# Dense stages by sample, and two heads' scores in turn, in a four-stage transformer tower on one core

## The chip, the cores and the metric

The kernel runs on one core of one Trainium2 chip. The metric is the device time of one execution in microseconds, the median of several runs. The engines are TensorE (PE; its weight loads are PEld), VectorE (DVE), ScalarE (ACT), GpSimd (POOL) and SyncE (SP), which here only issues transfers.

## What is computed

A batch of two images, 64x64 pixels, becomes 2 x 256 tokens of 192 features, and the tokens run through a chain of stages in float32:

- tokens from three patch sizes, then an attention with random features (L0a) and an MLP with three experts (L0f), every token weighted over all three;
- a softmax attention with 12 heads of 16 features (L1a);
- four T5 layers (T0 to T3), each a softmax attention with 12 heads of 64 features and a bias table, then an MLP 192-768-192; T1 and T3 also have eight experts of 192-768-192, two chosen for each token (T1m, T3m);
- a stage L2 with a compressed, decaying linear attention, a gated MLP (L2g), a gated shared MLP (L2s) and eight small gated experts (L2m);
- a stage L3 with a one-head attention (L3a), a 12-head softmax attention (L3b), an MLP (L3f) and four experts (L3m).

```python
def layer(x, wqkv, wo, w1, w2):            # one T5 layer, cut
    q, k, v = split_heads(rms(x) @ wqkv)   # 12 heads of 64
    p = softmax(q @ k.T + bias)            # per sample and head, 256 x 256
    x = x + (p @ v).merge() @ wo
    return x + relu(rms(x) @ w1) @ w2
# T1, T3: x += sum over 8 experts of cw[token, e] * (gelu(rms(x) @ w1e) @ w2e)
```

## The kernel before

All of the stream is in on-chip memory: `h`, `x` and `n` hold 4 tiles of 128 tokens x 192 features (tiles 0 and 1 are sample 0, tiles 2 and 3 sample 1). One program, `tower` (L1789), is run once for each engine by a subclass of `Side`; each engine emits its own instructions in that order, and semaphores with running totals join them. So the order of calls in `tower` is the order of work in every engine's queue, SP's and POOL's too.

**Dense products ("up").** For a product with a normalised input, the input is transposed (`_turn`), and kept as two parts, a rounded high part and the remainder (`xs`); the weights are likewise split by POOL in `split` (L1653) in two instructions, L1661 (high part) and L1663 (remainder), from `raw` to `parts`. `wide` (L698) makes one tile of 128 output features for 512 tokens of five matmuls of 128x512. ACT or DVE move it out of PSUM to `hid`. There are four PSUM banks in turn for it.

**"Down" products.** `products_down` (L762) multiplies `hid` or `ctxT` with the plain weights `wts`: per tile of 128 tokens six chunks (two for gated experts), in float32, of 192 columns; each is two records in the trace. Tiles 0 and 1 go to bank 4, tiles 2 and 3 to bank 5, and only the very first waits for the additions of the product before. DVE adds the result into `x` or `h` (`_add`, L1393).

**Between stages.** `settle` (L352) adds, normalises and transposes by sample: sample 0's normalisation, then sample 1's. `open` (L707) begins the next up product with sample 0's half (128x256 matmuls) for the first four output tiles, and puts sample 1's transposes in the middle of it.

**Experts.** `experts` (L462): up of expert e, then down of expert e-1. After up of expert 0 stands `route`, in which TensorE makes the logits, and DVE and POOL the gates; DVE needs these before its first addition.

**Attention.** `_softmax_heads` (L807 on TensorE) runs over 24 pairs of a sample and a head: scores of head i, transposes of the probabilities of head i-3, and each second turn the products with the values. Scores of a 64-feature head contract over 64 rows; odd and even heads lie in the two halves of the 128 partitions (`scores_of`, L799). Each is issued alone.

**Loads.** There are three slots for plain weights (`wts`), three for raw up weights (`raw`) and two for split ones (`parts`). SP's `_weights` (L1734) waits until the parcel three before is used; its `_unit` (L1727) waits until the split of the unit three before is done. TensorE's `_weights` (L607) waits for the weights where the program names them, which in `experts` is ahead of that expert's up product. POOL's `_unit` (L1649) splits unit u+1 when unit u is taken, and waits there for the use of unit u-1.

Of the kernel before, what the change touches and what calls it, by code (L numbers as in the profile page):

```python
# [18 lines left out]

# [13 lines left out]
P = 128  # L33
D = 192
# [229 lines left out]

class Side:


    def __init__(self, chip):
        self.c, self.sem = chip, chip.sem
        self.total = {n: 0 for n in SEMS}  # L270
        self.parcel = 0
        self.ring = 0
        self.units = 0
        self.halves, self.first_bank = [0, 1], 4
        self.opening = False
        self.used_at = {}
        self.freed = {}
# [31 lines left out]

    def _weights(self, n, views, sem, k):  # L310
        pass

    def unit(self):


        u = self.units
        self.units += 1
        self._unit(u)
        self.raised(split_ready=1)
        n = UNITS[u][1]  # L320
        both = self.c.parts[:, u % SPLIT, 0:4 * n].rearrange("p (s c n) -> p s c n", s=2, c=2)
        return both[:, 0, :, :], both[:, 1, :, :]

    def used(self, name, k=0):

        self.used_at[self.units - 1] = (name, self.total[name] + k)
# [25 lines left out]
    def settle(self, steps, src, scale=None, shift=None, split=True, full=False, add=None, opening=True):  # L352

        norms = [i for i, step in enumerate(steps) if not callable(step)]
        ready = []
        for half in range(2):  # L360
            if add is not None:
                self._add(half, *add)
            for i, step in enumerate(steps):
                if callable(step):
                    self._alone(half, step)
                    continue
                self._spread(half, *step)
                if half == 1 and i == norms[-1]:
                    self._turn(0, ready[0], src, scale, shift, split, full)
                self._normalise(half, *step)  # L370
                self.raised(var_ready=1, rstd_ready=1, norm_ready=1)
            if norms:
                ready.append(("norm_ready", self.total["norm_ready"]))
            elif add is not None:
                ready.append(("down_added", self.total["down_added"] + half + 1))
            else:
                ready.append(("o_copied", self.total["o_copied"]))
        if not norms:
            self._turn(0, ready[0], src, scale, shift, split, full)
        self.opening = opening  # L380
        self._turn(1, ready[1], src, scale, shift, split, full)
        if add is not None:
            self.raised(down_ready=2, down_added=2)
            self.free("down_ready")
            self.halves, self.first_bank = [0, 1], 4
        self.raised(turned=2)
        if split:
            self.raised(hi_ready=4, lo_ready=4)
        if full or not split:
            self.raised(turned_copied=2)  # L390
# [6 lines left out]
    def up(self, dst, func, bias=None, starts=None, keys=None):  # L397

        w = self.unit()
        starts = [P * m for m in range(FCH)] if starts is None else starts
        self._up(w, dst, func, bias, starts, keys)
        self.opening = False
        self.raised(up_ready=len(starts), hid_ready=len(starts))
        self.used("up_ready")
        self.ring += len(starts)
        return w  # L410

    def values(self, width, dst, dh, bias=None, w=None, first=0):


        if w is None:
            w = self.unit()
        per = width // 2 if width > 512 else width
        n = TILES * (width // per)
        self._values(w, width, per, dst, dh, bias, first)
        self.raised(v_ready=n, v_copied=n)  # L420
        self.used("v_ready")
# [5 lines left out]
    def softmax_heads(self, dh, bias, v, w):  # L427
# [7 lines left out]
        self.halves, self.first_bank = [1], 0  # L435
        n = B * H
        self.raised(s_ready=n, max_ready=n, p_ready=n, rden_ready=n, p_scaled=n, pt_ready=n, pt_copied=n,
                    av_ready=n // group, o_copied=n // group)
# [8 lines left out]
    def down(self, srcT, w, kch):  # L447


        self._down(srcT, w, kch)  # L450
# [5 lines left out]
    def add(self, target, mode=None):  # L456

        for half in range(2):
            self._add(half, target, mode)
        self.raised(down_ready=2, down_added=2)  # L460

    def experts(self, n, func, b1=None, target=None, weight=None, route=None):  # L462
# [3 lines left out]
        ws = []  # L466
        for e in range(n + 1):
            if e < n:
                ws.append(self.weights())
                self._up_e(e, self.unit(), func, None if b1 is None else b1 + FCH * e)  # L470
                self.opening = False
                self.raised(up_ready=FCH, hid_ready=FCH)
                self.used("up_ready")
                self.ring += FCH
            if e == 0 and route is not None:
                route()
            if e:
                wd = ws[e - 1][0].rearrange("p (c f) -> p c f", c=FCH)
                self._down_e(e - 1, wd, FCH if e < n else 0)
            if 0 < e < n:  # L480
                self.add(target, weight[:, :, e - 1:e])
                self.freed[self.parcel - 2] = ("down_ready", self.total["down_ready"])

    def gated(self, units, starts, width, wd, route=None):


        n = len(starts)
        for i in range(units):
            self._gated_up(self.unit(), i * n, starts, width, 0)
            self.opening = False  # L490
            self.used("gu_ready", (i + 1) * n)
        n *= units
        self.raised(gu_ready=n, silu_ready=n, hid_ready=n)
        if route is not None:
            route()
        self._down(self.c.hid[:, 0, :, :], wd, n)

    def gated_experts(self, n, target, weight):

        ws = []  # L500
        self._clear_repeats()
        for e in range(n + 1):
            if e < n:
                ws.append(self.weights())
                self._gated_up(self.unit(), 0, [0, HALF], D, 2 * (e % 2), HALF)
                self.used("gu_ready", 2)
                self.raised(gu_ready=2, silu_ready=2, hid_ready=2)
            if e:
                wd = ws[e - 1][0].rearrange("p (c f) -> p c f", c=2)
                self._down_gated(e - 1, wd, 2 if e < n else 0)  # L510
            if 0 < e < n:
                self.add(target, weight[:, :, e - 1:e])
                self.freed[self.parcel - 2] = ("down_ready", self.total["down_ready"])
# [51 lines left out]
    def _turn(self, *a): pass  # L565
    def _turn_latent(self, *a): pass
    def _up(self, *a): pass
    def _values(self, *a): pass
    def _softmax_heads(self, *a): pass
    def _down(self, *a): pass  # L570
    def _up_e(self, *a): pass
    def _down_e(self, *a): pass
    def _down_gated(self, *a): pass
# [25 lines left out]
class TensorSide(Side):  # L599
# [67 lines left out]
    def _turn(self, half, ready, src, scale, shift, split, full):  # L667
        self.second = (ready, src)
        if half == 0 or not self.opening:
# [1474 lines left out]
```

## Time and profile before

| what | value |
|---|---|
| median of 3 runs | 1399.61 us (1399.07 to 1402.36) |
| the profiled execution, own time | 1400.76 us |
| its span | 1398.9 us |
| mean granted TensorE clock | 0.927 |
| PE busy | 1165.7 us (83%), 6498 matmul records |
| DVE, ACT, POOL busy | 618.3, 458.9, 508.0 us |

In the rows below, times at the start of a line are microseconds from the start of the span. A float32 product is two records, a product with the split parts one. A clock of 1.00 is 2.4 GHz and one of 0.50 is 1.2 GHz; values between are means over a stretch.

### The profile page before, as it was taken

Reading aid. Unit: us, or ns where it says so; the run is one execution under the profiler, and the core shown is the slowest. Engines: PE = TensorE matmul, PEld = TensorE weight load, DVE = VectorE, ACT = ScalarE, POOL = GpSimd, SP = SyncE. Lnnn points to the kernel's source line nnn. Section 1 sums busy time; section 2 is a strip of 40 time slices with the busy share of each in tenths; the row PEclk is TensorE's granted clock in tenths of the full one; section 3 lists DMA queues with packets and bytes.
Section 4 is the critical chain, followed back from the end, with each engine's and each line's share of the span. In section 5 each row is a group of like instructions: output and inputs, shape, how many; then the busy total and the mean of one; then the engine's idle time right before and its main releaser. Section 6 shows DMA issues by size and latency. Waiting matters only on the chain. (4 is left out here: it accounts for less than half of the span.)

```text
span 1398.9 us, 17355 instructions
## 1 busy us (share of the span) xinstructions
PE 1165.7 (83%) x6498; PEld 962.4 (69%) x6498; DVE 618.3 (44%) x1556; ACT 458.9 (33%) x1119; POOL 508.0 (36%) x517
## 2 busy tenths in 40 slices
PE   0479596979989899999989989997376799769798
PEld 0367585766776689887677668996265678657688
DVE  0031555847537612115735743013675443558441
ACT  0122215536436432214724732221421111145231
POOL 6620333553344433235425433430402334236230
PEclk9997798989999999999999999998577999889989
DMA  6700412010010112332011012222000013200210
GB/s 163 147 23 0 159 54 79 1 48 37 20 60 1 41 40 80 118 126 85 1 40 40 1 40 78 81 83 99 23 1 18 17 35 119 82 1 1 80 40 12
DMA packets 22737, 76.04 MB, mean 54 GB/s; under 512 B 3166, under 2 KB 8798, under 8 KB 22398
## 3 DMA queue, kind: packets, MB, share of 16 engines
q1 hardware_dynamic: 20732, 70.44, 15.9%
q10 hardware_dynamic: 578, 4.20, 0.7%
q8 instruction: 52, 0.85, 0.3%
q0 software_dynamic: 1344, 0.30, 0.2%
q14 instruction: 31, 0.25, 0.1%
HBM read 71.38 MB, written 3.54 MB: 54 GB/s over the span
## 5 line engine op out<-in xcount | busy, mean ns | idle before, releaser
L605 PE MATMUL bank<-xs,parts 128*128 128x512 f32 (+1 forms) x1800 | 396.1, 378 | 63.2 <-DVE xs L1326 25.5
L605 PEld LDWEIGHTS bank<-xs,parts 128*128 128x128 f32 x1800 | 316.9, 208 | 126.5 <-DVE xs L1326 29.1
L605 PE MATMUL bank<-wts,hid 128*128 128x192 f32 x1568 | 268.1, 331 | 11.9 <-DVE h L1407 4.2
L605 PEld LDWEIGHTS bank<-wts,hid 128*128 128x128 f32 x1568 | 257.4, 191 | 22.4 <-issue 10.4
L1679 POOL TENSOR_SCALAR prob<-prob,rden 128x256 f32<-128x256 f32 x288 | 136.3, 487 | 144.6 <-DVE rden L1368 144.2
L1663 POOL TENSOR_TENSOR parts<-raw,parts 128x1536 fp32r<-128x1536 f32 (+5 forms) x60 | 182.4, 3039 | 5.0
L1669 POOL TENSOR_TENSOR rstd<-ve,neghalfs 128x2 f32<-128x2 f32 x48 | 33.7, 701 | 370.0 <-DVE ve L1284 195.2
L1661 POOL TENSOR_SCALAR parts<-raw 128x1536 fp32r<-128x1536 f32 (+5 forms) x60 | 79.2, 1320 | 240.6 <-PE bank L605 96.1
L1130 ACT ACTIVATE hid<-bank 128x512 f32<-128x512 f32 x120 | 70.5, 599 | 178.3 <-PE bank L605 177.8
L1142 ACT ACTIVATE prob<-spare,nmax 128x256 f32<-128x256 f32 x192 | 96.1, 501 | 77.8 <-DVE nmax L1364 73.7
L605 PE MATMUL bank<-hid 64*128 64x256 f32 (+1 forms) x400 | 107.6, 402 | 3.7 <-ACT hid L1121 3.1
L1362 DVE TENSOR_TENSOR spare<-bank,bias 128x512 f32<-128x512 f32 x96 | 66.0, 687 | 96.0 <-PE bank L605 96.0
L1407 DVE SCALAR_TENSOR_TENSOR x<-bank,cw,x 128x192 f32<-128x192 f32 x64 | 23.8, 413 | 169.1 <-PE bank L605 168.9
L839 PE MATMUL bank<-consts,prob 128*128 128x128 f32 x576 | 91.8, 282 | 1.2 <-POOL prob L1679 1.0
L839 PEld LDWEIGHTS bank<-consts,prob 128*128 128x128 f32 x576 | 64.6, 141 | 37.0 <-issue 27.3
L605 PEld LDWEIGHTS bank<-hid 64*128 64x128 f32 (+1 forms) x400 | 64.5, 186 | 35.2 <-issue 16.1
L605 PE MATMUL bank<-probT,vext 128*64 128x256 f32 (+3 forms) x722 | 71.1, 368 | 2.7 <-DVE probT L1016 1.6
L1079 ACT ACTIVATE xs<-bank,cols 128x256 fp32r<-128x256 f32 x40 | 16.8, 471 | 167.0 <-PE bank L682 167.0
L1364 DVE TENSOR_REDUCE nmax<-spare 128x2 f32<-128x512 f32 x96 | 65.9, 686 | 3.3
L1016 ACT COPY probT<-bank 128x512 f32<-128x512 f32 x96 | 54.2, 565 | 11.3 <-PE bank L839 11.3
L1142 ACT ACTIVATE prob<-bank,nmax 128x256 f32<-128x256 f32 x96 | 44.6, 471 | 24.6 <-DVE nmax L1364 24.6
L1685 POOL TENSOR_TENSOR gexp<-euler,gap 128x32 f32<-128x32 f32 x5 | 27.2, 5439 | 66.2 <-DVE gap L1452 66.2
(233 smaller groups left out, 1357.4 us busy)
## 6 DMA issues: line engine op xcount, KB each, us to landing
raw<-in_T1m_up SPq DMA_DIRECT2D x8, 768.0 KB, 5.3
raw<-in_T3m_up SPq DMA_DIRECT2D x8, 768.0 KB, 5.2
wts<-in_T1m_down SPq DMA_DIRECT2D x8, 576.0 KB, 3.7
wts<-in_T3m_down SPq DMA_DIRECT2D x8, 576.0 KB, 3.7
bias_rows<-reltab SPq DMA_DIRECT2D x1, 3072.0 KB
bias<-bias_rows SPq DMA_DIRECT2D x2, 1536.0 KB, 11.8
raw<-in_T_q SPq DMA_DIRECT2D x4, 768.0 KB, 4.4
raw<-in_T_k SPq DMA_DIRECT2D x4, 768.0 KB, 4.7
```

The source lines that it names most:

```text
L605: return self.pe.matmul(out, lhsT, rhs, start=first, stop=last)
L839: m = self.pe.transpose(c.bank[6 + j % 2][:, kt * SEQ + qt * P:kt * SEQ + qt * P + P], c.prob[:, j % PRING, qt, kt * P:kt * P + P], c.cons ...
L1016: copy(c.probT[:, j % TRING, :, :], c.bank[6 + j % 2][:, :].rearrange("p (k q) -> p k q", k=2)).then_inc(self.sem["pt_copied"], 1)
L1130: self.act.activation(c.hid[:, e % 2, m_, :], c.bank[(self.ring + m_) % 4][:, :], func, **kw).then_inc(self.sem["hid_ready"], 1)
L1142: m = self.act.activation(c.prob[:, i % PRING, qt, :], scores, ACT.Exp, bias=c.nmax[:, i, qt:qt + 1], accum_out=c.rsum[:, i, qt:qt + 1])
L1362: self.v(v.tensor_tensor(c.sbias[:, i % 2, :, :], s, c.bias[:, :, i % H, :], ALU.add))
L1364: v.tensor_reduce(c.nmax[:, i, :], s, AX.X, ALU.max, negate=True).then_inc(self.sem["max_ready"], 1)
L1661: self.pool.tensor_scalar(hi, raw, 1.0, 1.0, ALU.mult, ALU.mult).then_inc(self.sem["half_split"], 1)
L1663: self.pool.tensor_tensor(lo, raw, hi, ALU.subtract).then_inc(self.sem["split_ready"], 1)
L1669: self.pool.tensor_tensor(c.rstd[:, two], c.ve[:, two], c.neghalf[:, two, 0], ALU.pow).then_inc(self.sem["rstd_ready"], 1)
L1679: m = self.pool.tensor_scalar(p, p, c.rden[:, i, qt:qt + 1], 1.0, ALU.mult, ALU.mult)
L1685: self.pool.tensor_tensor(c.gexp[:, :, :], c.euler[:, :, :], c.gap[:, :, :], ALU.pow).then_inc(self.sem["gap_exp"], 1)
```

## The change

Each dense stage is written by sample. `settle`, `open`, `products_up` and `products_down` go; in their place `norm(half)` normalises one sample, `turn` transposes it, `up(w, half)` makes all output tiles for one sample (matmuls of 128x256), and `down(half)` makes and adds one sample's two tiles. A transpose that is waiting is put behind the first tile of the next `down` (or at `turn_at` in an `up`, or where `turn` is called). Up products of experts stay whole (512 tokens).

```diff
+    def _down(self, half, srcT, w, kch, name, behind, waiting):
+        c = self.c
+        for t in range(2):
+            self.pe.wait_ge(self.sem["down_added"], self.at("down_added", t - 1))
+            out, tok = c.bank[4 + t][:, 0:D], slice((2 * half + t) * P, (2 * half + t) * P + P)
+            for k in range(kch):
+                if t == 0 and name == "hid_ready" and not behind:
+                    self.pe.wait_ge(self.sem[name], self.at(name, k + 1 - kch))
...
+                m = self.mm(out, srcT[:, k, tok], w[:, k, :], k == 0, k == kch - 1)
+                if waiting and t == 0 and k == kch - 1:
+                    self._turn(*waiting)
             m.then_inc(self.sem["down_ready"], 1)
```

A single MLP, the experts and the gated MLPs:

```diff
+    def expert(self, func, b1, finish):
...
+        wd = in_chunks(self.weights()[0], FCH)
+        w = self.unit()
+        for half in range(2):
+            bias = None if b1 is None else c.cols[:, b1:b1 + FCH]
+            self.up(w, half, c.hid[:, 0, :, :], func, bias)
+            if half == 1:
+                self.used(w, "up_ready")
+            self.down(half, c.hid[:, 0, :, :], wd, FCH, "hid_ready", c.x)
...
+            finish(half)
+    def experts(self, n, func, b1, target, weight, route, finish):
...
+        for e in range(n):
+            wd.append(in_chunks(self.weights()[0], FCH))
+            w = self.unit()
+            self._up_e(e, w, func, None if b1 is None else b1 + FCH * e)
...
+            self.used(w, "up_ready")
...
+            if e == 0:
+                route()
+            elif e < n - 1:
+                for half in range(2):
+                    down(e - 1, half, FCH)
+                self.free_parcel("down_ready")
+        for half in range(2):
+            down(n - 2, half, FCH)
...
+            down(n - 1, half, 0)
...
+            finish(half)
+    def gated(self, units, starts, width, wd, target, mode, finish, route=None):
...
+        c, ws, n = self.c, [self.unit() for _ in range(units)], len(starts)
+        for half in range(2):
+            for i, w in enumerate(ws):
+                self._gated_up(w, half, i * n, starts, width, 0)
+                if half == 1:
+                    self.used(w, "gu_ready", (i + 1) * n)
...
+            self.down(half, c.hid[:, 0, :, :], wd, n * units, "hid_ready", target, mode, route=route if half == 0 else None)
```

`gated_experts` has the form of `experts` with two chunks. Splitting and raw loads now hang on `used` instead of `unit`, with both kept at the same distance in buffers:

```diff
-    def _unit(self, u):            # POOL
-        if u + 1 < len(UNITS):
-            self.split(u + 1)
+    def _used(self, u):
+        if u + SPLIT < len(UNITS):
+            self.split(u + SPLIT)
...
-    def _unit(self, u):            # SP
+    def _tokens(self):
+        for u in range(SPLIT + RAW):
+            self.load_unit(u)
+
+    def _used(self, u):
+        if u + SPLIT + RAW < len(UNITS):
+            self.load_unit(u + SPLIT + RAW)
+
+    def load_unit(self, u):
         name, n = UNITS[u]
         if u >= RAW:
             self.sp.wait_ge(self.sem["split_ready"], u - RAW + 1)
```

The scores of 64-feature heads are issued in pairs, and within a pair the matmuls of the two heads alternate:

```diff
+    def scores_pair(self, i, bias):
...
+        if i + 1 >= SRING:
+            name = "max_ready" if bias else "p_ready"
+            self.pe.wait_ge(self.sem[name], self.at(name, i + 1 - SRING + 1))
+        for qt in range(2):
+            at = b * SEQ + qt * P
+            for j in range(2):
+                q, k = self.scores_of(DK, h + j)
+                m = self.mm(c.bank[(i + j) % SRING][:, qt * SEQ:qt * SEQ + SEQ], q[:, at:at + P],
+                            k[:, b * SEQ:b * SEQ + SEQ], True, True)
+                if qt == 1:
+                    m.then_inc(self.sem["s_ready"], 1)
```

A T5 layer now reads, cut:

```diff
+        q, k = s.unit(), s.unit()
+        s.up(q, 0, c.hid[:, 0, :, :], ACT.Identity)
+        s.up(k, 0, c.hid[:, 1, :, :], ACT.Identity, turn_at=turn_at)
+        s.up(q, 1, c.hid[:, 0, :, :], ACT.Identity)
+        s.used(q, "up_ready")
+        s.up(k, 1, c.hid[:, 1, :, :], ACT.Identity)
+        s.used(k, "up_ready")
+        wv = s.unit()
+        s.softmax_start(dh, wide_bias)
+        s.values(wv, 0, FF, v, dh)
+        s.values(wv, 1, FF, v, dh)
...
+    wo = in_chunks(s.weights()[0], kch)
+    s.softmax_heads(dh, wide_bias, v, wo)
+    s.used(wv, "v_ready")
+    s.add(0, c.x, None, 0)
...
+    finish(0)
+    s.down(1, s.c.ctxT, wo, kch, "o_copied", s.c.x)
+    s.free("down_ready")
+    finish(1)
```

## Rows read from the trace of the kernel before

**Rows 1.** The page: granted TensorE clock in 40 slices, tenths of full speed.
```profile
PEclk9997798989999999999999999998577999889989
```

**Rows 2.** Timeline, TensorE, heads of layer T0: start, length, engine, line, operation.
```profile
330.39 1.13 PE L605 MATMUL bank<-hid 64*128 64x256 f32 x4
331.45 0.66 PE L839 MATMUL bank<-consts,prob 128*128 128x128 f32 x4
...
334.70 1.13 PE L605 MATMUL bank<-hid 64*128 64x256 f32 x4
```

**Rows 3.** Timeline, TensorE, the first three heads' scores of layer T0.
```profile
308.99 1.96 PE L605 MATMUL bank<-hid 64*128 64x256 f32 x12 [0.78 <-ACT hid L1121]
```

**Rows 4.** Windows: stretch, length, busy of PE, PEld, DVE, ACT, POOL, clock, DMA.
```profile
320.00:360.00 40.00, 40.00 (x222) 24.91 (x222) 29.89 (x67) 29.27 (x95) 17.81 (x38) 1.00 0.01 1
```

**Rows 5.** Timeline, TensorE: an expert's up and down in T1m; sample-wise up.
```profile
545.18 7.30 PE L605 MATMUL bank<-xs,parts 128*128 128x512 f32 x30
552.32 7.96 PE L605 MATMUL bank<-wts,hid 128*128 128x192 f32 x48
559.98 7.30 PE L605 MATMUL bank<-xs,parts 128*128 128x512 f32 x30
...
634.02 2.00 PE L605 MATMUL bank<-xs,parts 128*128 128x256 f32 x14
```

**Rows 6.** Timeline: a last use of a unit on TensorE, and POOL's next split.
```profile
1080.24 1.64 PE L605 MATMUL bank<-xs,parts 128*128 128x256 f32 x12 [0.28 <-DVE xs L1328]
...
1082.04 1.47 POOL L1661 TENSOR_SCALAR parts<-raw 128x1536 fp32r<-128x1536 f32 x1 [3.69 <-PE bank L605]
...
1083.60 3.49 POOL L1663 TENSOR_TENSOR parts<-raw,parts 128x1536 fp32r<-128x1536 f32 x1
```

**Rows 7.** Timeline of SP's queue, then transfers by line: count, size, median to landing.
```profile
313.46 0.33 SPq L1731 DMA_DIRECT2D raw<-in_T_v  x1
313.83 0.43 SPq L1740 DMA_DIRECT2D wts<-in_T_o  x1
...
wts<-in_T1m_down SPq DMA_DIRECT2D x8, 576.0 KB, 3.7
...
wts<-in_T_o SPq DMA_DIRECT2D x4, 576.0 KB, 5.1
...
wts<-in_L2m_down SPq DMA_DIRECT2D x8, 192.0 KB, 2.4
```

**Rows 8.** Timeline, TensorE: up and down of one gated expert in L2m.
```profile
1157.46 4.97 PE L605 MATMUL bank<-xs,parts 128*128 128x512 f32 x20
1162.27 2.76 PE L605 MATMUL bank<-wts,hid 128*128 128x192 f32 x16
```

**Rows 9.** Timeline, TensorE: the same product before and after a wait.
```profile
1131.89 4.95 PE L605 MATMUL bank<-xs,parts 128*128 128x512 f32 x20
...
1140.28 7.61 PE L605 MATMUL bank<-xs,parts 128*128 128x512 f32 x20 [3.45 <-DVE hid L1418]
```

**Rows 10.** Timeline: waits of one dense layer, first and last; DVE's normalisation chain.
```profile
371.25 4.14 PE L605 MATMUL bank<-wts,ctx 128*128 128x192 f32 x24 [0.73 <-DVE ctx L1377]
...
391.84 0.56 DVE L1400 TENSOR_TENSOR x<-x,bank 128x384 f32<-128x384 f32 x1 [8.92 <-PE bank L605]
...
394.61 0.55 DVE L1294 TENSOR_SCALAR n<-x,rstd 128x192 f32<-128x192 f32 x2 [0.89 <-POOL rstd L1669]
...
415.06 1.96 PE L605 MATMUL bank<-hid 64*128 64x256 f32 x12 [0.78 <-ACT hid L1121]
```

**Rows 11.** Timeline, T1m: the logits on TensorE and DVE's first additions.
```profile
513.92 1.85 PE L605 MATMUL bank<-cols,xT 128*128 128x8 f32 x16
...
530.03 1.52 DVE L1407 SCALAR_TENSOR_TENSOR x<-bank,cw,x 128x192 f32<-128x192 f32 x4
```

**Rows 12.** Timeline, TensorE: the first transposes after two chained normalisations (L0).
```profile
146.66 0.69 PE L679 MATMUL bank<-consts,x 128*128 128x128 f32 x2 [6.26 <-DVE x L1296]
```

**Rows 13.** Timeline, ACT: the queries of L1a.
```profile
226.05 8.14 ACT L1112 ACTIVATE hid<-bank,cols,consts 128x512 f32<-128x512 f32 x12 [2.73 <-PE bank L605]
```

More of the change, by code:

```diff
@@ L273, in __init__ @@
         self.units = 0
[L274 to L275 removed]
+        self.waiting = None
         self.used_at = {}
@@ L308, in free, with free_parcel @@
                 self.freed[n] = (name, self.total[name])
+    def free_parcel(self, name):
+        n = next(n for n in range(self.parcel) if n not in self.freed)
+        self.freed[n] = (name, self.total[name])
     def _weights(self, n, views, sem, k):
@@ L350, in bias_tiles @@
         self.raised(bias_loaded=32)
[L352 to L386, printed above, removed]
@@ new lines, in norm @@
+    def norm(self, half, steps, src, scale=None, shift=None, split=True, full=False, ready="norm_ready", behind=0):
+        for step in steps:
+            if callable(step):
+                self._alone(half, step)
+                continue
+            self._spread(half, *step)
+            self._normalise(half, *step)
+            self.raised(var_ready=1, rstd_ready=1, norm_ready=1)
+        assert self.waiting is None
+        self.waiting = half, (ready, self.total[ready] - behind), src, scale, shift, split, full
@@ L462, in experts @@
[L462 to L475, printed above, removed]
-                route()
[L477 to L500, printed above, removed]
-        self._clear_repeats()
[L502 to L513, printed above, removed]
+    def add(self, half, target, mode=None, first_bank=4):
+        self._add(half, target, mode, first_bank)
+        self.raised(down_added=2)
@@ L1341, in _values @@
                 to = dst[:, t, j * heads:j * heads + heads, 0:dh]
-                product = c.bank[4 + i % 4][:, 0:per].rearrange("p (h d) -> p h d", h=heads)
+                at = 4 + (2 * half * (width // per) + i) % 4
+                product = c.bank[at][:, 0:per].rearrange("p (h d) -> p h d", h=heads)
                 if bias is None:
@@ L1853, in tower @@
-    s.settle([rms_norm(c.x, c.n), affine("ln_f", None), layer_norm(c.h, c.x), rms_norm(c.x, c.n)], c.n, c.col("L2_ln"),
-             add=(c.x, last), opening=stop != 5)
-    if stop == 5: return s.store()
-    s.up(c.hid[:, 1, 0:1, :], ACT.Silu, starts=[0])
+    s.experts(3, ACT.Gelu, c.at_col["L0f_b1"].start, c.h, c.cw, route,
+              mlp_finish(s, [layer_norm(c.h, c.x), layer_norm(c.x, c.n)], c.n, c.col("L1_g"), c.col("L1_b")))
+    wo, kch = attention(s, "L1a", DH, c.v32, False, True, c.col("L1_bqk"), "L1_bv", "L1_b2")
@@ L1857, in tower @@
+    w = s.unit()
+    s.up(w, 0, c.hid[:, 1, 0:1, :], ACT.Silu, starts=[0])
+    s.turn()
+    s.up(w, 1, c.hid[:, 1, 0:1, :], ACT.Silu, starts=[0])
     wlat, wp = s.weights()
     s.latent(wlat)
+    s.used(w, "up_ready")
     s.turn_latent(c.ctx, c.hids, c.l2keys)
     s.decayed_heads()
-    s.settle([rms_norm(c.n, c.n)], c.n, c.col("L2_memn"), split=False, opening=False)
-    s.down(c.xT, in_chunks(wp, 2), 2)
-    s.settle([rms_norm(c.x, c.n)], c.n, c.col("L2_ffn"), add=(c.x, True))
+    for half in range(2):
+        s.norm(half, [rms_norm(c.n, c.n)], c.n, c.col("L2_memn"), split=False)
+        s.turn()
@@ L1901, in route @@
         s.bias(c.h, "L3m_b2", c.cw, 4)
-    s.experts(4, ACT.Gelu, c.at_col["L3m_b1"].start, c.h, c.cw, route)
-    s.add(c.h, c.cw[:, :, 3:4])
+    s.experts(4, ACT.Gelu, c.at_col["L3m_b1"].start, c.h, c.cw, route, lambda half: None)
     s.store()
```

486 lines of the change are left out of this document (268 added, 218 removed).

## The prediction, made before the changed kernel ran

> **What bounds the kernel now.** I read the page's shares first, then TensorE's timeline from end to end, then the other engines and SP's queue at each of its gaps. TensorE is busy 83% of the span. The other 17% lie in gaps at stage borders, and after the long ones the clock is down [rows 1], as in the slices of L2 (near 1000 and 1100 us). Inside the T heads and inside the experts TensorE has no gap at all: 40.00 busy of 40 [rows 4], and experts follow each other without a wait [rows 5]. So the time is TensorE's, and it changes where TensorE does less, or gets a new wait.
>
> **Paired scores: a gain.** Two heads take 334.70 - 330.39 = 4.31 us, and one head's four score records 331.45 - 330.39 = 1.06 us [rows 2]. At the start of T0 three heads' scores stand side by side, and 12 records take 1.96 us, not 3 x 1.06 = 3.2 [rows 3]: neighbouring heads, on different halves of the partitions, run beside each other. I take a pair at the price of one head, so 4.31 - 1.06 = 3.25 per pair, 1.63 a head. The next engines: DVE is busy 29.89/40 and ACT 29.27/40 of a head's 2.155 us [rows 4], so 1.61 and 1.58. All three are then nearly full; I take 1.65, 0.5 less. I count 20.5 of a layer's 24 heads (not the filling and the emptying of the loop), so 10.2 us, and 41 over four layers. Ends: 0 (another engine or a chain of latencies binds at today's pace) and 51 (1.06 for each of 48 pairs).
>
> The Trainium skill (TensorEngine Tiling (Array Packing), Performance Considerations) says that tiling speeds up TensorE but not the emptying of PSUM, which may become the bottleneck. By the busy times above DVE and ACT would bind at 1.6; a stricter reading, in which they bind at today's pace, makes this term 0 and the sum 1593 (rival 2).
>
> **Plain weights behind the raw loads: the large loss.** In the new program SP's `_used(u)` loads raw unit u+5, and first waits for the split of unit u+2. POOL starts that split only when TensorE has finished unit u. The next expert's `weights` stands behind it in SP's queue; and TensorE waits for those weights ahead of that expert's up product. Before, that transfer was issued when a down product two experts back was done. The chain now, from the point where up of expert e ends on TensorE and its next instruction would issue: 0.33 to the start of the split (POOL starts 0.16 after the modelled end 1081.88, and issue runs ahead of the modelled end by about 0.17) and 5.05 for the split [rows 6]; 0.05 to SP, 0.37 for the raw issue, and 5.1 until plain weights issued behind a raw load have landed [rows 7]; together 10.9. What covers it is down of expert e-1, 559.98 - 552.32 = 7.66 [rows 5]. So 3.2 us of wait per expert, for six of the eight; lower end 1.8 (3.7 to landing [rows 7]). Queued behind the waiting instruction is all of TensorE's work, and ACT and DVE wait for that. For expert 1 the cover is only the 1.85 of the router [rows 11]: 9.0. For expert 0 it is one sample's down, about 4.1: 6.8. T1m and T3m: 2 x (6.8 + 9.0 + 6 x 3.2) = 70. L0f: 9.0 + 3.2, less two old waits of 2.2: 10. L2m: split half as large, 2.7, and landing 2.4 to 3.0 [rows 7], chain 6.3 against a down of 2.46 [rows 8], so 3.85 x 6 + 6.3 = 29 (the tile-by-tile waits for DVE, 0.8 each, lie inside it). L3m: the last units load nothing, so none. Sum 109, from 70 to 125. The same order costs T layers a little: T_f's weights about 1.5 and T_o's 1.8, below.
>
> **The clock after these waits.** The same 20 matmuls take 4.95 us warm, and 7.61 after a wait of 3.45 [rows 9]: the clock fell to its lower level and gave 2.65 us away. There are about 25 of the new waits (8 in each of T1m and T3m, 2 in L0f, 7 in L2m), of about that length or longer. Waits of 0.7 leave it up [rows 10]: of the length in question there is one case. I take 0.6 of them: 40 us; ends 0 and 66.
>
> **Dense layers by sample.** Products: 128x512 costs (552.32 - 545.18)/30 = 0.238, 128x256 about (2.00 - 0.33)/13 = 0.128 [rows 5], so a tile done in two halves costs 1.28 instead of 1.19. Four of six tiles were in halves at each border already; some 10 more per T layer: +0.9 each. Waits of a layer: eleven, 6.5 us in all, from 371.25 to 415.06 [rows 10]. DVE's chain from the sum to the normalised tile is 395.16 - 391.84 = 3.3 [rows 10]. New: border out of the heads 0.73, then sample 0's transposes wait behind only one tile (2.0 us) of that chain: 1.9; T_f's weights 1.5 (split of the next q ends near 373, plus 5.9); inside the MLP and into q, k 5.9 to 6.5 us of products cover each chain: 0; remainder after the transposes in k 0.7; hid 0.6; T_o's weights 1.8. Together 7.2. So +1.6 a layer, +6; three cold borders (near 285, 490, 825 us) get warm, -8. Net -2, from -15 to +10.
>
> **Waits for gates.** From the logits' end (515.7) to DVE's first addition (530.0) are 14.3 us [rows 11]. Down now needs the first sample's additions before its second. In T1m and L0f the new weight wait gives DVE that time, no extra. In L3m there is no weight wait: +4. In L2s, sample 1's gate products stand behind the whole chain in DVE's queue, and TensorE has only 2.6 us of work (two of four bank pairs): without a split beside it the chain is some 12, so 9.6 of wait instead of 3.45 [rows 9]: +6. Sum +10 (0 to 25).
>
> **Other borders.** After two or more chained normalisations nothing of the next up can begin between the two samples: L0 to L0f (chain behind a wait of 6.26 [rows 12]) +3.4, L0a +1.3, L3f to L3m +8 (its bias is now added after both downs). Ends of experts, where sample 0's chain is covered by one tile instead of two: +1 each for three, +2.5 for T3m to L2. L2g to L2s: both slots are held until sample 1's up, so the split of the second L2s unit and then its down weights come late, 10.5 against 8: +2.5; L2m's first weights +2. Together +23, from 5 to 40. Keyed attentions (L1a, L3b): 12 ACT instructions of 128x512 in 8.14 [rows 13] become 24 of 128x256 of at least 0.45: +3 each; their o weights +2 each, L3f's +2: +12 (0 to 20).
>
> **Sum.** -41 + 109 + 40 - 2 + 10 + 23 + 12 = +151. The profiled execution took 1400.8 (span 1398.9 and 1.9 around it; the runs' median is 1399.6), so about 1552.
>
> **Rivals.**
> 1. *The clock stays up.* The new waits are broken by enough work on both sides. For it: the short waits of [rows 10] cost no clock. Against: [rows 9]. 1552 - 40 = 1512.
> 2. *The heads gain nothing.* DVE, ACT and TensorE all near 1.6 leave no slack, and a chain through them binds. For it: the three busy shares. Against: each head's stages run several heads ahead. 1552 + 41 = 1593.
> 3. *The weights are not late.* The mechanism is the landing time of the next expert's plain weights in SP's queue: if split, issue and landing fit in the 7.66 of one down, TensorE never waits. It decides at a chain of 7.66. For it: DVE, POOL and the transfers are idle enough. Against: the split alone is 5.05, and leaves 2.3 for a transfer that never took less than 3.7 here. Then 109, 40 and some 12 of the small weight waits go: 1552 - 161 = 1391, faster.
> 4. *The pairs do not run beside each other* in the loop, where transposes stand between them; then the change is rival 2 in time.
>
> **Chances.** My forecast 0.60; rival 1 0.20; rivals 2 and 4 0.13; rival 3 0.05; otherwise 0.02. The low end is rival 1 with the shorter landing, 1512 - 37 = 1475; the high end rival 2 with the upper waits, 1610. A measurement can tell about 0.3% (4 us). Faster 0.05 (rival 3), same 0.02, slower 0.93.
>
> **What would show each step.** In the new profile: in T1m the gap ahead of each 30-matmul up product, released by a DMA of wts, about 3 us, and 9 at the second expert; an expert's period of 18 or more instead of 14.8; the same product at 7.3 or near 11 us long, for the clock; L2m's period near 11.2 instead of 7.3; two heads in 3.3 instead of 4.31 us; SP's queue waiting on POOL's remainder line, with the wts transfer right behind a raw one. I am wrong if no up product waits for wts, or if two heads still take over 4 us.

## The result, and the profile after

The changed kernel takes 1553.6 us (median of 4 runs, 1552.3 to 1556.1), the kernel before 1399.5 beside it: ratio 1.110, 95% interval 1.108 to 1.112. The forecast was 1552. The sum was right; several of its terms were not, and the experiments say which.

The page of the changed kernel. First the busy times, then the granted clock in 40 slices (tenths), two of the costliest groups (busy, mean ns | idle before, mostly released by) and the transfers (count, size, median us to landing):

```profile
span 1550.5 us, 18162 instructions
PE 1154.7 (74%) x6758; PEld 970.1 (63%) x6758; DVE 593.1 (38%) x1596; ACT 483.4 (31%) x1248; POOL 508.2 (33%) x517
...
PEclk9997598999999799999999889985778798979789
...
L647 PE MATMUL bank<-xs,parts 128*128 128x256 f32 (+1 forms) x2060 | 411.1, 363 | 170.5 <-DMA wts<-in_T1m_down 35.6
L647 PE MATMUL bank<-hid 64*128 64x256 f32 (+1 forms) x400 | 60.9, 416 | 7.7 <-POOL parts L1707 7.1
...
raw<-in_T1m_up SPq DMA_DIRECT2D x8, 768.0 KB, 4.4
wts<-in_T1m_down SPq DMA_DIRECT2D x8, 576.0 KB, 5.4
```

TensorE's busy share fell from 83% to 74%. TensorE stands idle for 170.5 us ahead of the up products, and the largest single part of that, 35.6 us, is ended by a plain weight transfer. The clock is below nine tenths in 16 slices instead of 11 [rows 1], 12 of them in the second half. The waits of TensorE (engine, tile, line, released by: us in all, times, longest) name the same thing three times, once for each long row of experts:

```profile
PE bank L647 <- DMA wts<-in_T1m_down: 35.6, 8, 9.2
PE bank L647 <- DMA wts<-in_L2m_down: 30.9, 8, 6.5
PE bank L647 <- DMA wts<-in_T3m_down: 29.1, 7, 9.2
```

In TensorE's timeline (start, length, operation, [idle before and its end]) this is one gap an expert. First T1m, then the same in L2m:

```profile
518.15 8.61 PE L647 MATMUL bank<-xs,parts 128*128 128x512 f32 x30 [7.22 <-DMA wts<-in_T1m_down]
...
537.61 9.08 PE L647 MATMUL bank<-xs,parts 128*128 128x512 f32 x30 [9.16 <-DMA wts<-in_T1m_down]
...
557.83 8.81 PE L647 MATMUL bank<-xs,parts 128*128 128x512 f32 x30 [3.35 <-DMA wts<-in_T1m_down]
...
577.39 7.27 PE L647 MATMUL bank<-xs,parts 128*128 128x512 f32 x30 [2.94 <-DMA wts<-in_T1m_down]
584.50 7.96 PE L647 MATMUL bank<-wts,hid 128*128 128x192 f32 x48
595.60 8.80 PE L647 MATMUL bank<-xs,parts 128*128 128x512 f32 x30 [3.14 <-DMA wts<-in_T1m_down]
...
1243.62 6.48 PE L647 MATMUL bank<-xs,parts 128*128 128x512 f32 x20 [3.02 <-DMA wts<-in_L2m_down]
...
1256.43 4.93 PE L647 MATMUL bank<-xs,parts 128*128 128x512 f32 x20 [2.90 <-DMA wts<-in_L2m_down]
```

These lines answer [rows 5] and [rows 8], where no up product waited and an expert followed the last after 14.8 us (T1m) and 7.3 (L2m). Now it is 18.2 to 20.2 and 11.4 to 15.3. For T1m the predicted waits were 6.8 (first expert), 9.0 (second) and 3.2 (later ones); the gaps are 7.2, 9.2 and 2.9 to 3.5. The up products behind the first two take 8.6 and 9.1 us instead of 7.3, and four of the six behind the later ones 8.8. SP's queue shows where the transfer stands, in the same expert, and the summary of SP's waits what SP stands for:

```profile
571.83 0.33 SPq L1784 DMA_DIRECT2D raw<-in_T1m_up  x1
572.20 0.43 SPq L1793 DMA_DIRECT2D wts<-in_T1m_down  x1
```

```profile
SPq L1784 <- POOL parts L1707: 1342.5, 57, 81.3
```

The weights for the product at 577.39 leave at 572.20, right behind a raw load, and that raw load left when POOL had split a unit (566.81 to 571.81 us in POOL's timeline). They land about 5 us later. Before, such a transfer took 3.7 us [rows 7], and SP issued it ahead of the raw load (530.70 and 531.07 us in its timeline).

The heads gained. Two periods of the loop in T0:

```profile
357.89 1.13 PE L647 MATMUL bank<-hid 64*128 64x256 f32 x8
358.96 0.66 PE L866 MATMUL bank<-consts,prob 128*128 128x128 f32 x4
359.54 1.08 PE L647 MATMUL bank<-probT,vext 128*64 128x256 f32 x8
360.56 0.66 PE L866 MATMUL bank<-consts,prob 128*128 128x128 f32 x4
361.14 1.13 PE L647 MATMUL bank<-hid 64*128 64x256 f32 x8
```

Eight score records take the 1.13 us that four took [rows 2], and two heads take 361.14 - 357.89 = 3.25 us instead of 4.31. TensorE has no gap; the windows view of eight such periods (stretch, length, busy of PE, PEld, DVE, ACT and POOL, clock) shows how near the next engines are, 94% for VectorE:

```profile
357.90:383.80 25.90, 25.90 (x193) 16.14 (x193) 24.41 (x56) 23.79 (x81) 14.47 (x31) 1.00 0.01 2
```

Where the 151 us lie, from the first up product of each stage to that of the next, in one profiled execution of each kernel (e1, e5, e2 and e10 are the experiments below; L0 is all up to L1a's first product; a product that begins on one sample counts from there). A stage that no edit touched can differ by up to 4.2 us between two traces, as start and L0 do before and in e2:

| Stage | before | after | e1 | e5 | e2 | e10 |
|---|---|---|---|---|---|---|
| start and L0 | 213.6 | 240.7 | 231.1 | 222.9 | 217.8 | 212.3 |
| L1a | 74.2 | 79.0 | 72.7 | 73.2 | 73.4 | 72.3 |
| T0 | 109.2 | 97.0 | 95.0 | 95.6 | 99.8 | 95.6 |
| T1, heads | 85.7 | 77.4 | 77.4 | 78.2 | 75.9 | 77.5 |
| T1, dense part | 24.0 | 24.0 | 16.6 | 16.4 | 25.0 | 16.5 |
| T1m | 123.0 | 162.6 | 131.9 | 122.8 | 123.0 | 122.8 |
| T2 | 106.3 | 94.9 | 94.0 | 94.2 | 96.5 | 95.2 |
| T3, heads | 85.8 | 77.7 | 77.4 | 77.5 | 76.0 | 77.3 |
| T3, dense part | 24.0 | 23.6 | 16.6 | 16.5 | 24.2 | 16.5 |
| T3m | 130.3 | 160.9 | 138.8 | 132.2 | 130.3 | 126.7 |
| L2 attention | 97.4 | 105.2 | 105.8 | 106.3 | 95.3 | 105.7 |
| L2g, L2s | 58.2 | 75.8 | 69.9 | 69.8 | 58.0 | 69.9 |
| L2m | 70.0 | 110.2 | 70.5 | 65.0 | 68.4 | 64.3 |
| L3a, L3b | 97.2 | 105.6 | 96.3 | 96.2 | 99.4 | 99.2 |
| L3f, L3m to the end | 99.8 | 115.9 | 112.8 | 104.9 | 99.8 | 103.0 |

### The profile page after: what moved, and what is told of

Its sections match the earlier page's. It is cut to its first block and busy times, and to the rows that moved or that the text cites. A ratio compares the mean times of both kernels' runs of the same rounds, so it can differ in the third digit from the quotient of the medians.

```text
span 1550.5 us, 18162 instructions
## 1 busy us (share of the span) xinstructions
PE 1154.7 (74%) x6758; PEld 970.1 (63%) x6758; DVE 593.1 (38%) x1596; ACT 483.4 (31%) x1248; POOL 508.2 (33%) x517
## 5 line engine op out<-in xcount | busy, mean ns | idle before, releaser
L647 PE MATMUL bank<-xs,parts 128*128 128x256 f32 (+1 forms) x2060 | 411.1, 363 | 170.5 <-DMA wts<-in_T1m_down 35.6
L647 PEld LDWEIGHTS bank<-xs,parts 128*128 128x128 f32 x2060 | 345.2, 214 | 231.9 <-issue 48.8
L647 PE MATMUL bank<-wts,hid 128*128 128x192 f32 x1568 | 275.7, 333 | 14.8 <-DVE h L1443 13.7
L1159 ACT ACTIVATE hid<-bank 128x512 f32<-128x512 f32 x96 | 57.4, 598 | 241.9 <-PE bank L647 241.9
L1147 ACT ACTIVATE hid<-bank 128x256 f32<-128x256 f32 x158 | 60.7, 384 | 77.1 <-PE bank L647 77.0
L647 PE MATMUL bank<-hid 64*128 64x256 f32 (+1 forms) x400 | 60.9, 416 | 7.7 <-POOL parts L1707 7.1
L647 PE MATMUL bank<-ctx,hid 128*128 128x256 f32 x192 | 53.7, 408 | 10.3 <-DMA wts<-in_L3b_o 5.2
L716 PE MATMUL bank<-consts,n 128*128 128x128 f32 x60 | 15.5, 348 | 60.0 <-DVE n L1330 38.7
```

Source lines behind the costliest of these rows:

```text
L647: return self.pe.matmul(out, lhsT, rhs, start=first, stop=last)
L1147: m = self.act.activation(out, bank, func, **kw)
L1159: self.act.activation(c.hid[:, e % 2, m_, :], c.bank[(self.ring + m_) % 4][:, :], func, **kw).then_inc(self.sem["hid_ready"], 1)
```

## The experiments

Medians of all runs; the ratio is to the kernel before on the same chip.

| Kernel | us | ratio, 95% interval |
|---|---|---|
| e1: raw loads put back | 1413.9 | 1.010 (1.008 to 1.012) |
| e2: before, with pairs alone | 1364.7 | 0.973 (0.970 to 0.976) |
| e3: changed, without pairs | 1596.5 | 1.139 (1.137 to 1.142) |
| e4: changed, TensorE waits later | 1413.6 | 1.009 (1.007 to 1.011) |
| e5: e1 with two banks by turns | 1374.2 | 0.981 (0.979 to 0.984) |
| e6: changed, with those banks alone | 1549.1 | 1.107 (1.104 to 1.110) |
| e7: e5 with the borders mended | 1353.4 | 0.967 (0.964 to 0.969) |
| e8: changed, waits filled with products | 1543.2 | 1.102 (1.099 to 1.104) |
| e9: e7, L2s's transposes in their place | 1358.3 | 0.970 (0.969 to 0.972) |
| e10: e9, L2g's ups together | 1356.3 | 0.969 (0.967 to 0.971) |
| e12: e10 without pairs | 1395.6 | 0.996 (0.994 to 0.998) |
| e13: e10, memsets later | 1348.9 | 0.962 (0.960 to 0.965) |

### Are the weights late, and is that all? (e1, e4)

```diff
     def _tokens(self):            # SP, e1
-        for u in range(SPLIT + RAW):
-            self.load_unit(u)
+        self.load_unit(0)
 
-    def _used(self, u):
-        if u + SPLIT + RAW < len(UNITS):
-            self.load_unit(u + SPLIT + RAW)
+    def _unit(self, u):
+        if u + 1 < len(UNITS):
+            self.load_unit(u + 1)
```

> The changed kernel with SyncE's raw loads hung on the taking of a unit again, one unit ahead (the load of unit u+1 is issued where unit u is taken), so that no load of plain weights stands behind a raw load whose copy is still to be split. Nothing else is changed. Theory A (the plain weights come late because they are queued behind those raw loads): the waits for T1m_down (35.6 us), L2m_down (30.9) and T3m_down (29.1) and the smaller ones of L0f, T_o, L1a_o, L3b_o, L3f and L2s (some 40 together) go, and with them the expert products at the lower clock, about 29 us: 1380 to 1400 us, T1m's period back to 14.8 us. Rival B (the up and down products by sample themselves take the time, and the weights are only what arrives last): TensorE then waits for something else in the same places, 1500 us or more. Rival C (the transfers are slow because raw and plain weights move together): a landing still takes 5 us, and the waits shrink but stay, 1430 to 1480.

e4 leaves SP's queue alone and moves TensorE's wait behind the up product:

```diff
     def _weights(self, n, views, sem, k):        # PE, e4
-        self.pe.wait_ge(self.sem[sem], self.at(sem, k))
+        self.due.append((sem, self.at(sem, k)))
...
     def _down(self, half, srcT, w, kch, name, behind, waiting):
+        self.arrived(1 if behind else 0)        # waits for all that is due, but for the next expert's
```

> The changed kernel with its loads in their new order, but TensorE waits for plain weights ahead of the first product that reads them instead of ahead of the up products of the same expert. Theory A: a chain of about 11 us behind the end of the last up is then hidden by the downs (7.5 us) and the next up (7.3 us), no wait is left in the experts, and the time is that of the kernel with the raw loads put back, 1380 to 1400 us. Rival C (the loads themselves are slow or are held up longer and longer): each expert still waits, now ahead of its down, above 1450. Rival B (the by-sample work itself): 1500 or more.

1413.9 and 1413.6: two mends that have only this wait in common give the same 140 us. In e1 SP issues the weights ahead of the raw load again:

```profile
540.38 0.33 SPq L1792 DMA_DIRECT2D wts<-in_T1m_down  x1
540.75 0.43 SPq L1783 DMA_DIRECT2D raw<-in_T1m_up  x1
```

No product of either kernel waits for plain weights any more, and the period of T1m is 14.8 us from the third expert on. Rivals B and C are out: by-sample products do not hide behind the weights, and the transfers are not slow (in e4 they still land 5.3 us after their issue, and nobody waits). But both kernels stay 14 to 34 us above the 1380 to 1400 expected, and above the kernel before by 14. Something else was there. In e1's timeline of TensorE it stands in T1m's first down:

```profile
500.05 1.84 PE L647 MATMUL bank<-cols,xT 128*128 128x8 f32 x16
501.75 7.25 PE L647 MATMUL bank<-xs,parts 128*128 128x512 f32 x30
508.84 4.06 PE L647 MATMUL bank<-wts,hid 128*128 128x192 f32 x24
518.58 6.97 PE L647 MATMUL bank<-wts,hid 128*128 128x192 f32 x24 [5.68 <-DVE x L1443]
525.26 7.30 PE L647 MATMUL bank<-xs,parts 128*128 128x512 f32 x30
```

Sample 0's down fills banks 4 and 5, one tile in each. Sample 1's needs them empty, and VectorE can add sample 0's only when it has the gates, at 518.1 us: they come from the logits, which are done at 501.9. The gap is 5.7, and the 24 products behind it take 6.97 us instead of 4.06, at the lower clock, so the third up begins 8.7 us late.

### A wait that was covered (e5, e6)

```diff
     def _down(self, half, srcT, w, kch, name, behind, waiting, own):      # PE
         for t in range(2):
-            self.pe.wait_ge(self.sem["down_added"], self.at("down_added", t - 1))
-            out, tok = c.bank[4 + t][:, 0:D], slice((2 * half + t) * P, (2 * half + t) * P + P)
+            if own:                                # the down of a weighted expert
+                self.pe.wait_ge(self.sem["down_added"], self.at("down_added", -2 if self.was_own else 0))
+                out = c.bank[4 + self.own_bank][:, t * D:t * D + D]
...
```

(`own_bank` changes between 0 and 1 with each such down; VectorE reads there, behind both tiles.) e5 has this and e1's order, e6 has it alone.

> The kernel with the raw loads put back (e1) and one thing more: a weighted expert's down keeps a sample in one bank, and the samples take banks 4 and 5 in turn, as in the kernel before, so that the second sample's products need not wait until the gates have let the first sample's be added. Theory A2 (what is left of the loss in e1 is mostly this wait, which the late weights had covered in the changed kernel): the gap of 5.7 us inside the first down of T1m with the slow product behind it (8.7 us together) goes, the same in T3m, 11 in L0f, 10 in L3m and 0.8 an expert in L2m, some 44 us: 1365 to 1378 us. Rival (the products by sample are dearer in themselves, or the norms at the borders take the time): 1405 to 1414, the wait only moves ahead of the next down.

> The changed kernel with the banks alone, its loads left late. If the waits for the gates lie under the waits for the weights, the 44 us of e5 don't come: only L3m, whose weights are early in the changed kernel too (a gap of 7.3 us), gains its 8 to 10 us, 1541 to 1548 us. If the two waits add up, 1505 to 1515.

e5: 1374.2, 39.7 us under e1. The gap is gone in its timeline, T1m is back at 122.8 us:

```profile
495.06 7.25 PE L650 MATMUL bank<-xs,parts 128*128 128x512 f32 x30
502.15 7.96 PE L650 MATMUL bank<-wts,hid 128*128 128x192 f32 x48
509.81 7.30 PE L650 MATMUL bank<-xs,parts 128*128 128x512 f32 x30
```

e6: 1549.1, only 4.5 under the changed kernel, less than the 8 to 10 expected (its runs lie 8.5 apart). L3m, whose weights are early, lost its gap of 7.3 us; L2m's waits for weights grew from 30.9 to 35.7. The same edit is worth 40 us with the weights on time and 4.5 with them late: in the changed kernel the two waits run side by side. Read the other way, the late order of the loads costs e6 - e5 = 175 us where no wait for gates stands behind it, and 140 where those waits take its place.

### The clock (e8)

```diff
     def experts(...):
         for e in range(n):
+            if n == 8:
+                self._fill({0: 26, 1: 34}.get(e, 12))
             wd.append(in_chunks(self.weights()[0], FCH))
...
+    def _fill(self, n):                            # PE
+        self.split_rows()
+        for i in range(n):
+            self.mm(self.c.bank[7][:, :], self.c.xs[:, 0, 0:P], self.c.xs[:, 0, :], i == 0, i == n - 1)
```

> The changed kernel with products that nobody reads (128x512, into bank 7) ahead of TensorE's wait for the plain weights in T1m and T3m: 26 and 34 at the first two experts, 12 at each later one, which is a little less than the waits of 7.2, 9.2 and 3 us. The loads stay as late as they are. If the slow up products (8.6 to 9.1 us instead of 7.3 in about half of the experts) come from TensorE's standing still ahead of them, they go back to 7.3: some 9 us in T1m and 6 in T3m, 1535 to 1543 us, a granted clock a little above 0.89. If the lower clock has another cause, or the cold part costs nothing because the weights' chain starts later by the same amount, 1550 to 1556.

```profile
569.25 3.06 PE L650 MATMUL bank<-xs 128*128 128x512 f32 x12
572.62 7.26 PE L650 MATMUL bank<-xs,parts 128*128 128x512 f32 x30 [0.31 <-DMA wts<-in_T1m_down]
579.72 7.96 PE L650 MATMUL bank<-wts,hid 128*128 128x192 f32 x48
587.39 3.06 PE L650 MATMUL bank<-xs 128*128 128x512 f32 x12
590.86 7.26 PE L650 MATMUL bank<-xs,parts 128*128 128x512 f32 x30 [0.41 <-DMA wts<-in_T1m_down]
```

Every up product of T1m and T3m is back at 7.2 to 7.3 us though its weights come no sooner, and the kernel is 10.4 us faster by doing more work; the granted clock is 0.908 instead of 0.889. In the changed kernel's trace the slow ones are 9.3 us over (T1m) and 6.8 (T3m). T1m gained 9.1 of its 9.3. T3m gained little, because the last experts there waited only 2.4 us or not at all, and the 12 products are longer than that.

### The pairs (e2, e3, e12)

e2 is the kernel before with `scores_pair` and the two lines that call it; e3 and e12 take those lines out of the changed kernel and of e10.

> The kernel before with nothing but the alternating scores of two heads in the four T layers. If pairs save what the trace of the changed kernel shows (3.25 us for two heads instead of 4.31), it is 24 heads by 0.53 us by 4 layers, 51 us: 1345 to 1352 us. If they save what was taken in the prediction, 1.65 us for a head, 41 us: 1358. Rival (the saving in the changed kernel comes from the work by sample around the heads): within 10 us of the kernel before, 1390 to 1400.

> The changed kernel with each head's scores by themselves again; the rest is kept. If the two parts of the change are independent, it is slower by the same 51 us, 1600 to 1606 us, and the experts' waits stay as they are. If pairs only save time that would otherwise hide the late loads of the layer behind the heads, the loss is smaller, 1570 to 1590.

> e10 with each head's scores by themselves: the work by sample alone, with loads, banks and borders mended. If pairs are worth in it what they are worth in the changed kernel (42.9 us from e3), 1399 us, no different from the kernel before: then the mended first half of the change gains nothing worth having by itself. If the work by sample saves what e10 stands under pairs alone (8.5 us), 1390 to 1396.

Pairs save 35.5 us alone (1400.2 to 1364.7), 42.9 in the changed kernel, 39.3 in e10. The period is 3.25 us in e2 as well:

```profile
330.13 1.13 PE L605 MATMUL bank<-hid 64*128 64x256 f32 x8
331.20 0.66 PE L859 MATMUL bank<-consts,prob 128*128 128x128 f32 x4
331.78 1.08 PE L605 MATMUL bank<-probT,vext 128*64 128x256 f32 x8
332.80 0.66 PE L859 MATMUL bank<-consts,prob 128*128 128x128 f32 x4
333.38 1.14 PE L605 MATMUL bank<-hid 64*128 64x256 f32 x8
```

By stages e2 gains 9.4, 9.8, 9.8 and 9.8 us in the four layers, not the 12.7 that 24 heads by 0.53 would give: the first pairs and the last don't run at that pace. So the 51 expected of e2 and e3 was wrong, and the 41 of the prediction near. And e12: the work by sample, with its loads, banks and borders mended, is 0.4% faster than before (interval 0.2 to 0.6); nearly all of what e10 gains is the pairs.

### The borders (e7, e9, e10, e13)

In the changed kernel sample 0's transposes stand inside sample 1's first down. Behind three norms they are not ready, and the rest of the downs stands behind them. Changed kernel, T3m to L2:

```profile
1029.94 0.69 PE L716 MATMUL bank<-consts,n 128*128 128x128 f32 x2 [7.95 <-DVE n L1330]
...
1031.28 6.94 PE L647 MATMUL bank<-wts,hid 128*128 128x192 f32 x36
...
1051.78 0.69 PE L716 MATMUL bank<-consts,n 128*128 128x128 f32 x2 [12.98 <-DVE n L1330]
```

```diff
     def down(...):
+        late = self.waiting and self.long          # more than one norm ahead of the transposes
+        self._down(half, srcT, w, kch, name, behind, None if late else self.waiting, own)
...
         self.add(half, target, mode, own=own)
+        if late and not hold:                      # hold: one more expert's down follows
+            self.turn()
...
     # experts(), e == 0 (L0f, L3m), and L0a in the same way:
+                self.up(w, 0, c.hid[:, 0, :, :], func, bias)
+                self.turn()
+                self.up(w, 1, c.hid[:, 0, :, :], func, bias)
...
     # gated(), L2s in e9, L2g too in e10:
+        ups(0)
+        self.turn()
+        ups(1)
+        if route is not None:
+            route()
```

> e5 with the borders mended: behind more than one norm the transposes of sample 0 stand behind all of sample 1's downs instead of inside the first of them; the first up of L0a, L0f and L3m runs sample 0 while sample 1 is still normalised; the shared experts' gates (L2s) come behind the ups of both samples. Expected: 8 us at T3m to L2a, 4 each at L0a, L0f and L3m, 6 in L2s, 1 or 2 in L1a, some 27 us under e5: 1338 to 1350 us, faster than pairs alone (1364.7). Rival (VectorE's chain of norms is the bound at these borders and only the place of the wait changes): within 8 us of e5.

> e7 with the transposes of sample 1 put between the two samples' ups of the shared experts (L2s), where e7 left them behind both: in e7 the ups and the router of L2s read sample 1's rows of the layer before. The same number of instructions, so within 3 us of e7: 1350 to 1357 us, under pairs alone (1364.7) by some 11.

> e9 with L2g's ups of both samples ahead of the first down too. If the gap of 6.2 us ahead of sample 1's second unit (its products wait for VectorE's multiplications, which stand behind sample 0's norm in VectorE's queue) is all that the order costs, it goes and nothing takes its place: 5 to 8 us under e9, 1343 to 1350. If sample 0's norm is then what TensorE waits for instead, within 2 us of e9.

e7 leaves out the turn of sample 1 ahead of the shared experts' ups, which then read rows of the layer before; it took 1353.4. e9 has that turn in its place and took 1358.3, 16 under e5 where 27 were expected of e7. By stages (e5 against e10 in the table) L0 gave 11, T3m 5.5, L3f with L3m 2, and L3a with L3b took 3 more, which was not traced. L2g and L2s gave nothing: with both samples' ups first, TensorE stands 5.1 us for the gates inside the shared experts' down instead of 7.6 ahead of an up, and waits for transposes and norms come in. e10 is 2.0 us under e9, within their intervals, where 5 to 8 were expected: the gap of 6.2 us in L2g is gone, and TensorE stands 4.4 us for sample 0's norm instead. In that norm two of VectorE's operations take 1.62 and 2.33 us beside a split; the same ones take 0.56 and 0.17 for sample 1.

Behind T3m TensorE still waits 11.5 us for sample 1's transposes, and VectorE's and POOL's timelines of e10 show why:

```profile
920.62 0.70 POOL L1740 TENSOR_TENSOR rstd<-ve,neghalfs 128x2 f32<-128x2 f32 x1 [2.18 <-DVE ve L1346]
921.27 2.66 POOL L1763 MEMSET ctx<- 128x3072 f32 x1
923.87 1.38 POOL L1764 MEMSET vext<- 128x1536 f32 x1
```

```profile
914.74 0.55 DVE L1356 TENSOR_SCALAR n<-x,rstd 128x192 f32<-128x192 f32 x2 [0.88 <-POOL rstd L1740]
...
921.36 4.23 DVE L1356 TENSOR_SCALAR n<-x,rstd 128x192 f32<-128x192 f32 x2 [0.88 <-POOL rstd L1740]
```

The same operation takes 0.55 us alone and 4.23 beside the memsets; it began 0.09 after the first and ended 0.3 after the second.

```diff
     def _latent(self, w):                          # POOL, e13
         self.pool.wait_ge(self.sem["down_ready"], self.at("down_ready"))
+        self.pool.wait_ge(self.sem["norm_ready"], self.at("norm_ready"))
         self.pool.memset(c.ctx[:, :, :], 0.0)
```

> e10 with one wait more on GpSimd: it clears the tiles of L2's attention (two memsets, 4 us) only when VectorE has written the last normalised rows ahead of L2. In e10, as in the changed kernel, VectorE's last operation of that norm takes 4.2 us beside these memsets, where the same operation takes 0.55 elsewhere. If the memsets hold it up, it is back at about 0.6, TensorE's transposes start 3.6 us sooner, and the time is 3 us under e10, 1351 to 1354, if L2's own chain doesn't wait for the cleared tiles. If the operation is slow for another reason, it stays at 4.2 and the time at 1356.

```profile
917.87 0.55 DVE L1356 TENSOR_SCALAR n<-x,rstd 128x192 f32<-128x192 f32 x2 [0.87 <-POOL rstd L1740]
```

0.55 again, TensorE's wait there is 7.8 instead of 11.5, and the time is 1348.9, 7 us under e10 where 3 were expected (their intervals do not meet). About half of the 7 is this operation; the rest was not traced to a place. This is the fastest kernel of the study, 3.8% under the kernel before.

## Why the prediction was right, and where it was not

The time was 1553.6 for 1552, and the likeliest case, with the late weights as its main term, is what happened. That it came so near is luck, as several terms missed and cancelled. Point by point:

- **Pairs, -41.** Measured -42.9 in the changed kernel (e3) and -35.5 alone (e2). The period is 3.25, not the 3.3 I allowed for VectorE and ScalarE: they are 94% and 92% busy, but TensorE still binds. Rival 2 is out. The Trainium skill (TensorEngine Tiling (Array Packing), Performance Considerations) warns that emptying PSUM may become the bottleneck; here VectorE came within 6% of it.
- **Late weights, +109.** Right in mechanism and place, and near in size. T1m 35.6, T3m 29.1, L2m 30.9, L0f 9.4 + 3.2: together 108.2 us. To set this against the term, 2.2 for two old waits of L0f come off, and the 2.5 ahead of L2m's first expert, which the prediction has under the borders: 103.5 for 109. T3m has less because its last four experts waited 1.7, 2.4, 2.4 us and not at all. The chain held: the split, an issue of a raw load, and a landing of 5.4.
- **The clock, +40: about 10 too much.** The up products behind the gaps are 9.3 + 6.8 us over in T1m and T3m, 3.6 in L0f, and 10.7 in L2m, in sum 30. The term took 2.65 us for 0.6 of the gaps, from the one case of [rows 9], a wait of 3.45. The share was near, 17 of 25 products, but each of these lost 1.8 us on average, and 1.5 behind waits of 2.9 to 3.5. The size of the single loss is what the term had wrong. e8 shows that standing still is the cause. So rival 1 is out.
- **Dense layers by sample, -2: 14 too little gain.** T0 to T3 with their dense parts, without the 14.2 us of waits ahead of T1m and T3m, took 54.5 us less; e2 puts 38.8 of it on the pairs, which leaves -16. Most of it lies where T1 and T3 pass through their dense part: 16.4 to 16.6 us in e1 and e5, 24 before. The waits for T_f's and T_o's weights, 1.5 and 1.8 a layer in the sum, came to 0.4 at most and to 2.2 in T0, 1.1 or less in T1 to T3.
- **Gates, +10.** L3m has the wait (7.3 us for 4), L2s waits 7.5 for the 9.6. That T1m and L0f would show none was right, for the reason given: the weight wait lies over it. I did not price what lies under it: 40 us (e5). This is where rival 3 was mis-sized. It said 1391 if the weights were on time; e1 puts them on time and takes 1413.9.
- **Other borders, +23, and keyed attentions, +12: too small.** From L2's first product to L2m's it is 25 us more, where 2.5 + 2.5 + 2 and 6 of the gates, 13, stood. The terms left out the memset beside the norm (3.7) and VectorE's multiplications for sample 1 behind sample 0's norm (6.2, in which VectorE's scaling takes 5.03 us beside a split instead of 0.67), and L2s's weights cost 6.0, not 2.5. They also left out the downs queued behind a turn that isn't ready, a wait of 8 just ahead of L2; mending it gave 5.5. L0 has some 13 us besides weights and clock, where 5.7 stood, though two traces of the same work lie 4.2 apart there. L1a and L3b with L3f's weights have 13 for 12 (the o weights 5 us each and L3f's 3.5, not 2 each). L3f and L3m together have 16 for 12 (8, the gates 4). The gates, borders and keyed attentions together came to some 72 us, where 45 stood.

So the main term carried the sum, and it came within 2 us by luck: the weights, the clock and the dense layers were 5, 10 and 14 us too pessimistic, and the gates and borders some 27 too optimistic.

## What to carry to other kernels

A queue that runs ahead must not hold an item that waits late in front of one that is needed soon: one late raw load ahead of each expert's plain weights cost 140 us here, and either another order of two issues or a later wait on the consumer's side mended it. A wait that lies under a longer one shows in no profile; before removing the longer one, look at which buffers and which results the steps behind it need, since the next wait (here 40 us for the gates, because a sample's down filled both banks instead of one of them by turns) appears only then. Judge the parts of a change alone: the pairs gave 2.7% at once, while the work by sample had to have its loads, banks and borders mended to be worth 0.4%.

## What the runs showed of the hardware that I had not expected

- VectorE's scaling of two 128x192 tiles takes 0.55 us, and 4.23 beside POOL's memsets (e10), and 0.55 when they come later (e13). The same happened unseen in the changed kernel beside a split, 5.03 us at 1157.58 for a scaling that takes 0.67. The Trainium skill (SBUF — State Buffer, Who interferes with whom) says that VectorE and GpSimd share a pair of SBUF ports under an exclusive lock, which a VectorE operation of the tensor_scalar kind can need, and that the later one is blocked whole. The trace agrees, and shows more: in e10 the first of the two scalings lasts 4.00 us, from 0.09 us behind the start of the first memset to 0.1 behind the end of the second, so it waited for both. In e1 it lengthens the very wait for the gates: beside a split two small operations of VectorE take 1.44 and 3.25 us, ahead of the gap of 5.7 us, where the same ones take 0.17 each in L2s of the changed kernel.
- Work that nobody reads made a kernel faster: 12 products of 3.06 us in each wait took 10.4 us off (e8), because TensorE kept its higher clock level.
- After a gap of 2.9 to 3.5 us the clock falls in some experts and not in others, with the same products ahead of it: 2.94 and 7.27 us, 3.35 and 8.81. In the changed kernel's L2m an up product took 6.48 us behind a gap of 2.46, and 4.93 behind one of 2.90. No run here shows what decides.
